# A third slot 0 iteration before slot 1, and VectorE's order of masks, accumulator copies and statistics within a step

## What was changed

In ITERS the iteration (0, 2) moves ahead of (1, 0), so slot 0 runs three iterations before slot 1, and at the end of slot 1 three of its iterations follow each other. On VectorE, within a step, the evacuations of pieces come first, then both masks, then the copy of the accumulators, and then the statistics of the pieces that were taken.

```diff
-ITERS = [(0, 0), (0, 1)]
-for _j in range(6):
-    ITERS += [(1, _j), (0, _j + 2)]
-ITERS += [(1, 6), (1, 7)] + [(sl, j) for sl in (2, 3) for j in range(NPAIR)]
+ITERS = [(0, 0), (0, 1), (0, 2)]
+for _j in range(5):
+    ITERS += [(1, _j), (0, _j + 3)]
+ITERS += [(1, 5), (1, 6), (1, 7)] + [(sl, j) for sl in (2, 3) for j in range(NPAIR)]
...
                 for p in (DONE[s - 1] if s else []):
                     if not ON_ACT[p]:
                         take(p)
-                        stats(p)
                 for it, e in enumerate(END):
                     if s == e + 3 and STEPS[it + 1] < 7:
                         scale_av(it)
                 mask(2 * s)
+                mask(2 * s + 1)
                 if s in END:
                     copy_av(END.index(s))
-                mask(2 * s + 1)
+                for p in (DONE[s - 1] if s else []):
+                    if not ON_ACT[p]:
+                        stats(p)
```

## What the kernel has to compute

```python
qkv = einsum('bsi,oi->bso', x, W_qkv)            # x: [4, 4096, 1024]
Q, K, V = split into 16 heads of 64; Q, K = apply_rope(Q), apply_rope(K)
scores = Q @ K^T / 8, causal mask; attn = softmax(scores)
x = layernorm(x + (attn @ V) @ W_o^T)
x_int = clip(round(x / scale), -127, 127)
x = layernorm(x + (x_int * scale) @ (ternary_weight - 1)^T + bias)
```

## Baseline

| what | value |
|---|---|
| time, median of 3 runs | 905.78 us (904.13 to 906.25) |
| profiled execution, its own time | 906.36 us |
| its span, slowest core (core 6) | 904.7 us |
| spans of the 8 cores | 893.9 to 904.7 us |
| TensorE busy | 840.1 us (93%) |
| ScalarE busy | 666.6 us (74%) |
| VectorE busy | 442.6 us (49%) |
| granted TensorE clock, by core | 0.989 to 0.997 |
| chain that ended last | TensorE 74%, DMA 8%, issue 7%, ScalarE 5%, VectorE 4% |

### Profiler output for the unedited kernel

One profiled execution on the slowest core, in us unless ns is written; L12 is line 12 of the kernel. 1 busy time (PEld: TensorE's weight loads), 2 busy tenths in 40 slices (PEclk: granted clock), 3 DMA queues, 4 the chain that ended last, 5 costly groups with the idle time before them and its releaser, 6 DMA issues.

```text
span 904.7 us, 16648 instructions; the slowest of 8 cores (893.9 to 904.7 us)
## 1 busy us (share of the span) xinstructions
PE 840.1 (93%) x4772; PEld 365.1 (40%) x4772; DVE 442.6 (49%) x914; ACT 666.6 (74%) x926; POOL 20.7 (2%) x42
## 2 busy tenths in 40 slices
PE   3999999699999999999999999999999999999787
PEld 1346455333444353334543333333333333333333
DVE  2234532554566555432555434554553454444686
ACT  1323333578888888888888888889979889889575
POOL 4000000000000000000000000000000000000000
PEclk9999999999999999999999999999999999999988
DMA  8998954764474526434357628421441404411122
GB/s 129 152 185 196 190 154 145 157 203 122 147 180 135 140 82 132 161 105 163 121 84 246 140 78 281 160 95 76 149 162 51 169 1 169 169 49 47 47 71 93
DMA packets 49721, 120.71 MB, mean 133 GB/s; under 512 B 3939, under 2 KB 34787, under 8 KB 45028
## 3 DMA queue, kind: packets, MB, share of 16 engines
q1 hardware_dynamic: 44164, 98.58, 32.8%
q0 software_dynamic: 5472, 21.07, 14.9%
HBM read 107.16 MB, written 33.55 MB: 156 GB/s over the span
## 4 chain that ended last, share of the span: by engine, by line
PE 74%; DMA 8%; issue 7%; ACT 5%; DVE 4%; POOL 1%; ACTq 0%; DVEq 0%; SPq 0%; POOLq 0%
PE pAS L474 24%; PE pSC L451 15%; PE pFl L411 11%; PE pFl L407 7%; PE pFl L419 5%; ACT exp_b L589 5%; DMA w_v<-wvT 5%; PE pFl L432 4%; PE pFl L423 4%; PE pSC L432 1%; DMA q_scr<-krot 1%; DVE avs L747 1%; PE pSC L423 1%; DMA v_scr<-v_stg 1%; DMA q_run<-q_scr 1%
## 5 line engine op out<-in xcount | busy, mean ns | idle before, releaser
L589 ACT ACTIVATE exp_b<-pSC 128x1024 bf16<-128x1024 f32 (+2 forms) x576 | 516.3, 950 | 93.6 <-PE pSC L451 88.8
L474 PE MATMUL pAS<-exp_b,v_run 128*128 128x512 bf16 (+7 forms) x1280 | 279.4, 345 | 11.6 <-DVE avs L747 4.7
L451 PE MATMUL pSC<-q_run,k_run 64*128 64x512 bf16 (+7 forms) x1280 | 185.8, 346 | 19.8 <-ACT exp_b L589 8.9
L474 PEld LDWEIGHTS pAS<-exp_b,v_run 128*128 128x128 bf16 x1280 | 98.3, 98 | 143.9 <-issue 76.1
L407 PE MATMUL pFl<-x_T,w_k 128*128 128x512 bf16 x512 | 125.4, 386 | 13.4 <-DMA x_T<-x_kvT 12.0
L451 PEld LDWEIGHTS pSC<-q_run,k_run 64*128 64x128 bf16 x1280 | 58.6, 93 | 170.1 <-issue 161.9
L411 PE MATMUL pFl<-w_v,x_T 128*128 128x512 bf16 x512 | 121.7, 379 | 1.4 <-DMA w_v<-wvT 1.4
L407 PEld LDWEIGHTS pFl<-x_T,w_k 128*128 128x128 bf16 x512 | 49.2, 99 | 72.3 <-issue 21.7
L663 DVE TENSOR_TENSOR rcos<-kraw,cs_b 128x1024 bf16<-128x1024 bf16 (+1 forms) x64 | 35.8, 559 | 81.6 <-ACT kraw L511 48.8
L411 PEld LDWEIGHTS pFl<-w_v,x_T 128*128 128x128 bf16 x512 | 48.9, 98 | 57.8 <-issue 3.8
L511 ACT CAST kraw<-pFl 128x512 bf16<-128x512 f32 x48 | 28.0, 585 | 56.7 <-PE pFl L407 33.6
(11 more groups left out here) (79 smaller groups left out, 437.5 us busy)
## 6 DMA issues: line engine op xcount, KB each, us to landing
v_scr<-v_stg SPq DMA_DIRECT2D x8, 1536.0 KB, 6.3
v_run<-v_scr SPq DMA_DIRECT2D x8, 1536.0 KB, 7.9
v_run<-v_scr SPq DMA_DIRECT2D x8, 1152.0 KB, 7.7
x_T<-x_kvT POOLq DMA_DIRECT2D x8, 1024.0 KB, 10.8
k_scr<-krot SPq DMA_DIRECT2D x32, 256.0 KB, 4.5
y<-x_own SPq DMA_DIRECT2D x16, 512.0 KB, 5.6
k_run<-k_scr SPq DMA_DIRECT2D x8, 1024.0 KB, 6.0
out<-y SPq DMA_DIRECT2D x16, 512.0 KB, 2.9
```

Source lines behind the costliest of these rows:

```text
L451: mm = te.matmul(pSC[u % 2][:, e * 512 + off:e * 512 + off + nc_], k_run[bi][r, (t0 + t) * 128:(t0 + t + 1) * 128], q_run[it % 4][r, c0:51 ...
L474: mm = te.matmul(pAS[hh][:, c0:512], v_run[bi][:, w0:w0 + 128], exp_b[u % 4][:, hh * 512 + off:hh * 512 + off + nc_], **place)
L589: sc.activation(exp_b[u % 4][:].rearrange("p (e c) -> p e c", e=2)[:, :, 0:w], pSC[u % 2][:].rearrange("p (e c) -> p e c", e=2)[:, :, 0:w] ...
```

## Expected

The prediction took TensorE (93% busy) to bound the kernel, so only its standing time could come back. It summed 905.8 - 5.2 (load) - 1.5 (statistics) + 0.7 (copy) = 899.8 us, range 897.3 to 903.4.

## On the chip

New time over old: 1.0041, so close to no change.

The changed kernel takes 908.97 us (median of 20 runs) against 906.2 us before (median of 20), a ratio of 1.0041 with a 95% interval of 1.0029 to 1.0053. By the ratio it is slower by about 3.7 us.

A forecast was written before the change was run, and what follows sets the result against it.

The forecast's parts named there:

- The statistics: Late stage, VectorE: statistics ahead of masks and copies are part of TensorE's 2.8 and 2.6 us waits; moving them wins 1.5 us.
- The load of slot 1: Start of slot 1: iteration (0, 2) there covers the 5.9 us wait for K and Q; 5.2 us counted as won.
- The three steps: Iteration (0, 2) ahead of slot 1: its steps take 6.8 us, so slot 1 starts after the load's old landing.
- The copy behind the second mask: Steps beginning a slot 0 iteration: accumulator copies wait behind the second mask, seven times, mostly under filler matmuls; 0.7 us lost.
- The case that the prediction named as the strongest against it: Those seven copies each land about 1.3 us late, costing 9 us; the load returns only 5.2: 909.6 us.

## Looking back

### Why the prediction was wrong

**The statistics, the main cause of the measured outcome.** In the late stage, where attention and output projection run together, the prediction took TensorE's waits for masked exponentials and for avs (2.8 and 2.6 us) to be partly the statistics ahead of masks and copies on VectorE, and counted 1.5 us won by moving these behind. This is the step that failed, by its sign. At the three long waits it was not the statistics that stood in the way but the four instructions of normalisation and quantisation, 2.9 us of work in a row. They close the step before, and the statistics' new place is ahead of them. In their old place the statistics filled time in which VectorE waited for an exponential; in the new one they push that chain, and with it the next masks or the next copy, back by 0.6 us. The three waits grew from 1.4 to 2.0, 1.7 to 2.3 and 1.5 to 2.1 us. With the statistics moved late in the three steps ahead of these waits alone, three instructions of 0.69 us, the kernel before became 0.54% or 4.9 us slower (0.33 to 0.75%; medians 911.13 against 904.73 us). With the same three put back in the changed kernel, it took 904.11 us and stood at 0.9996 of the kernel before (0.9982 to 1.0011).

Three short waits for avs, 0.9 us in sum, did go away in the changed kernel, as the prediction argued. They bought nothing: waits for exponentials grew from 4.8 to 5.8 us in the same stretch.

**The clock, a term that the prediction did not have.** In or right behind the longer waits TensorE's granted clock fell from 2.4 to 1.2 GHz on many cores. Between 665 and 685 us one core of eight showed it before, five after; between 555 and 575 us none before, four after; between 835 and 860 us two before, all eight after. Over four kernels with those statistics early and four with them late, the time at half clock, from the start of slot 2 to 20 us behind the start of the last attention step, was 2.3 against 10.4 us. From the start of slot 2 to the end the late ones take 4.4 us more; the waits themselves, 0.6 us longer at each of the three places, are 1.8 us of it, and the other 2.6 us go with the clock. That the clock and not some other thing makes these 2.6 us is worked out, not isolated: no run held the clock and lengthened the waits. The Trainium skill, "TensorE: Matmul & The Clock Gate", section "What's actually happening", says that the gate follows how busy TensorE has been recently and that it is free-running, not reset when a kernel starts. The trace is in keeping with it: at the same place, with the same wait of 2.3 us for the copy, core 1 dropped and core 3 did not.

**The load of slot 1.** The prediction said that three more steps of slot 0 would cover the load on which TensorE waited 5.9 us, and counted 5.2 us. The mechanism was right: slot 1's scores start without waiting for their data, and 1.0 us of waiting is left, on the load of the third iteration. (That iteration reads the keys of chunks 0 and 1, not of chunk 0 alone as the prediction has it; its load went out early all the same, on core 3 its K at 164.44 us, where slot 1's went at 174.42 in the kernel before.) The three steps took 7.3 us where 6.8 us was forecast, and 6.7 us in the run with the order of iterations changed alone. But the sum left out what short iterations in a row do on VectorE. There is one buffer avs; the scaling of an iteration comes three steps into the next, which for a three-step iteration is the step of the next copy. Rope, piece, scaling and copy queue up, and TensorE waits 2.2 us for the copy (2.7 us in the run with the order of iterations changed alone). That run took 1.2 us less than the kernel before (ratio 0.9987, 0.9974 to 0.9999). Its trace shows where the rest went. Between the first scores and the start of slot 2, in the mean of 8 cores, the wait for the load fell from 5.4 to 1.0 us, but those for avs rose from 2.1 to 2.7 us and those for masked exponentials from 1.4 to 2.8 us; all of TensorE's waits there fell only from 12.6 to 10.7 us. The four kernels with the new order reach the start of slot 2 1.9 us sooner after their first scores than the four with the old one (198.1 against 200.0 us, means of all cores). So the term counted as 5.2 us measured 1 to 2 us.

**The copy behind the second mask.** Counted as 0.7 us lost. The changed kernel with the statistics put back, which keeps this part, has a ratio of 0.9982 (0.9967 to 0.9997) to the kernel before; with the order of iterations changed alone, so without this part, it is 0.9987 (0.9974 to 0.9999). The times show no price. The traces show one of about the size that was counted: between the first scores and the start of slot 2 TensorE's waits come to 12.6 us with the statistics alone moved and 13.8 us with the copy moved too, and in the new order of iterations to 10.7 us without this part and 11.1 to 11.5 us with it. The case that the prediction named as the strongest against it, 9 us lost here, did not come about.

**The sum.** The first half won about 1 to 2 us instead of 5.2, and the second lost 3 to 5 us instead of winning 0.8 net of the copy: 908.97 us against 899.8 forecast. Not all cores drop their clock, and only the slowest core counts, so the two profiled executions alone do not give the size of the loss: the slowest core's span went from 904.7 to 905.8 us, the mean of the eight from 898.5 to 902.8 us.

### What to carry to other kernels

Before moving an instruction of an in-order engine "to the end", look at what then stands behind it, and at whether it filled a wait in its old place. A long row of low-priority work that ends a step is charged to the next step's urgent work, and its start time is what matters. When TensorE's longest waits grow, here from about 1.5 to about 2 us, read the granted clock of every core: three waits longer by 0.6 us each went with 4.4 us, and the clock is the likeliest reason for what the waits do not explain. When a DMA wait is covered by running short iterations in a row, check the single buffers that each iteration hands over, because their copies and scalings now fall into the same step.

### What the runs showed of the hardware that was not expected

Waits of 2.0 and 2.3 us in a stretch where TensorE was otherwise nearly full came with a fall to 1.2 GHz on many cores, and waits of 1.4 and 1.7 us at the same places rarely did. Over the four kernels with long and the four with short waits, it was 16 against 0 of 32 cores between 555 and 575 us, and 20 against 4 of 32 between 665 and 685 us. At the third place, 835 to 860 us, the split is less clean: 30 of 32 cores with a wait of 2.1 us, but also 16 of 32 with one of 1.5 us. There another wait, of 2.5 us for y (L699), follows on most cores, so the first wait is not alone. The old wait for slot 1's load, 4.4 to 7.1 us by core, came with half clock on all eight cores before, 3.4 or 6.8 us long. Between the first scores and the start of slot 2 the time at half clock fell from 6.0 us in the mean core before to 2.6 us after.

VectorE runs in order. In the changed kernel, in the timeline of core 3 above, the exponentials for two masks were not there yet, and it idled 0.35 and 0.30 us although the statistics' input had been written before. The Trainium skill, "TensorE: Matmul & The Clock Gate", section "Architectural detail: the array is 16× 32×32, not 1× 128×128", lists VectorE's queue as strictly first in, first out, and this trace agrees.
